# Loop registers set beforehand, the sweep's matrices made by ScalarE in the rounds, the coupling asked for when x has landed, drive's half copies as they come

**Profile.** How to read it: one execution, slowest core, us unless ns; L and a number is a source line. 1 busy time by engine, 2 the same in 40 slices (tenths; PEclk the granted TensorE clock), 3 DMA queues, 4 the chain that set the end, 5 groups by cost and what they waited for, 6 DMA issues and landing times.

```text
span 88.8 us, 1508 instructions; the slowest of 8 cores (85.7 to 88.8 us)
## 1 busy us (share of the span) xinstructions
PE 64.0 (72%) x508; PEld 43.5 (49%) x508; DVE 54.3 (61%) x142; ACT 35.6 (40%) x89; POOL 33.0 (37%) x89
## 2 busy tenths in 40 slices
PE   4999200059999998996069999999894649743940
PEld 4999100059736996661028464755262316523410
DVE  0618008960596889422037358399999999976750
ACT  6019904280134415090064549599870000650000
POOL 7478992019998898999600000000000000000000
PEclk9999995555558996599955599999999999965579
DMA  0499993000000000000000000000000000000033
GB/s 2 34 286 180 291 279 144 0 0 7 0 4 0 0 7 0 0 0 0 0 4 0 0 0 0 7 0 0 0 0 0 0 0 0 0 7 4 0 118 118
DMA packets 1480, 3.31 MB, mean 37 GB/s; under 512 B 320, under 2 KB 448, under 8 KB 1472
## 3 DMA queue, kind: packets, MB, share of 16 engines
q1 hardware_dynamic: 1152, 2.17, 9.9%
q0 software_dynamic: 320, 1.05, 3.8%
HBM read 2.69 MB, written 0.52 MB: 36 GB/s over the span
## 4 chain that ended last, share of the span: by engine, by line
POOL 26%; DVE 25%; PE 19%; issue 11%; DMA 11%; ACT 3%; POOLq 1%; DVEq 0%
DMA near_rows<-table,row 11%; POOL bridge L713 6%; PE bank L605 5%; PE bank L591 4%; POOL p_of_q L695 4%; DVE shift L904 3%; POOL p_end_eye L695 3%; DVE cubic L913 3%; DVE change L963 3%; PE bank L656 2%; POOL coup_half L726 2%; PE bank L610 2%; POOL p_of_p L695 2%; POOL begin_eye L695 2%; DVE drive L741 2%
## 5 line engine op out<-in xcount | busy, mean ns | idle before, releaser
L605 PEld LDWEIGHTS bank<-shift,coup_half 128*128 128x128 f16 x128 | 8.6, 107 | 5.0 <-issue 2.5
L605 PE MATMUL bank<-shift,coup_half 128*128 128x128 f16 x128 | 9.6, 235 | 0.2
L487 PE MATMUL bank<-drive_half,eighth_eye 128*128 128x32 f16 x32 | 2.6, 238 | 9.4 <-ACT drive_half L366 9.4
L479 PE MATMUL bank<-ones 128*128 128x128 f32 x48 | 8.3, 356 | 1.2 <-POOL ones L675 1.2
L479 PEld LDWEIGHTS bank<-ones 128*128 128x128 f32 x48 | 8.1, 269 | 1.2 <-POOL ones L675 1.2
L517 PE MATMUL bank<-drive,eye 128*128 128x512 f32 x8 | 6.0, 868 | 3.0 <-DVE q_end L741 3.0
L487 PEld LDWEIGHTS bank<-drive_half,eighth_eye 128*128 128x128 f16 x32 | 2.2, 126 | 9.5 <-issue 9.5
L591 PE MATMUL bank<-p,minus_eye 128*128 128x512 f32 x4 | 4.1, 1120 | 3.8 <-issue 3.8
L426 ACT ACTIVATE tanh_q<-point 128x512 f32<-128x512 f32 x6 | 3.7, 624 | 4.8 <-DVE point L934 3.4
L458 ACT ACTIVATE norm_tmp<-change 128x1024 f32<-128x1024 f32 x1 | 1.1, 1057 | 10.2 <-DVE change L963 10.2
L713 POOL TENSOR_TENSOR bridge<-bridge,drive_half 128x128 f16<-128x128 f16 x6 | 4.9, 821 | 0.5
(11 more groups left out here) (215 smaller groups left out, 168.5 us busy)
## 6 DMA issues: line engine op xcount, KB each, us to landing
coup<-coupling SPq DMA_DIRECT2D x2, 512.0 KB, 8.2
x_t<-x SPq DMA_DIRECT2D x2, 256.0 KB, 5.2
out<-y SPq DMA_DIRECT2D x2, 256.0 KB, 2.1
eye<-identity SPq DMA_DIRECT2D x1, 64.0 KB, 5.0
near_rows<-table,row POOLq DMA_INDIRECT x4, 8.8
small_t<-small SPq DMA_DIRECT2D x1, 4.0 KB, 2.0
```

The source lines that it names most:

```text
L479: t.matmul(unread, ones[:], ones[:], start=True, stop=True)
L487: t.matmul(of_drive[:, c], eighth_eye[:], drive_half[:, c, eighths(j)], start=c == j == 0, stop=c == NC - 1 and j == L - 1)
L605: m = t.matmul(into[:, c], coup_half[:, j, P * c:P * (c + 1)], shift[:, h, j], start=False, stop=c == j == NC - 1, skip_group_check=k > 0)
```

**Starting point.**

- median of 3 runs: 90.11 us (89.83 to 90.37)
- the profiled execution: 90.67 us, its span 88.8 us (core 2, the slowest; cores 85.7 to 88.8)
- busy in the span: PE 64.0 us (72%), PE weight load 43.5, DVE 54.3 (61%), ACT 35.6 (40%), POOL 33.0 (37%)
- mean granted TensorE clock of the core: 0.827 of full speed
- the chain that ended last, by engine: POOL 26%, DVE 25%, PE 19%, issue 11%, DMA 11%, ACT 3%
- first to last `bridge` sum on POOL (trace): 19.7 to 25.8 us
- ACT, 8 matrices 128x128 `lean_eye` (trace): 1.69 us
- ACT idle before round 3's `tanh_pair` (trace): 1.81 us
- PE, 16 coupling matmuls of block 0, stage 0 and stage 1 (trace): 1.91 and 1.05 us
- PE, fp32 pair 128x512 with `p_kept_eye` (trace): 1.08 us

**Reference program.**

```python
# L0: linear interpolation along the feature axis, at the places of cond (per row, the same for all 256 steps)
x = x + w0 * take(x, i0) + w1 * take(x, i1)
# L1: 256 RK4 steps (DT = 0.01) with q0 = p0 = cond and x as the drive
def derivative(q, p, drive):
    i_couple = tanh(q) @ coupling.T          # 512 x 512
    dq = q - q**3 / 3 - p + drive + i_couple + bias
    dp = 0.08 * (q + 0.7 - 0.8 * p)
q, p = clip(q + DT/6*(dq1+2*dq2+2*dq3+dq4), -20, 20), clip(p + ..., -20, 20)
x = x + q_of_every_step
```

**Patch.** The registers that the loops test are set to 1 before the loop and loaded from `again` at the end of a pass, the `consts_set` waits go to the first users inside the sweep, and `again` is no longer preset. ScalarE makes 16 of the sweep's matrices within rounds 1 and 2; GpSimd makes the other three before the bridge. SP asks for the coupling after both halves of x. ScalarE makes drive's half copies chunk by chunk and splits the coupling's two brief copies around the first tanh of round 0. One of four chunks of the reference sums goes from round 2 to round 3, and there are 32 warm-up matmuls for 24.

```diff
--- before.py
+++ after.py
@@ -94,8 +94,7 @@
 P_REST = sum(a - b for a, b in zip(P_ON_Q, P_HALF))
 
 
-WARM_UP = 24
-ASKED_FIRST = 1
+WARM_UP = 32
 
 
 SWEEP_BOUND = 8e-2
@@ -235,7 +234,7 @@
         brief_ready, half_ready, lean_eyes_ready, p_eye_ready, fill_eyes_ready, bump_eyes_ready, sweep_eyes_ready, share_eyes_ready = (sem(n) for n in (
             "brief_ready", "half_ready", "lean_eyes_ready", "p_eye_ready", "fill_eyes_ready", "bump_eyes_ready", "sweep_eyes_ready", "share_eyes_ready"))
         consts_set, p_begun, y_stored, y_free = (sem(n) for n in ("consts_set", "p_begun", "y_stored", "y_free"))
-        gather_asked, bridged = (sem(n) for n in ("gather_asked", "bridged"))
+        bridged = sem("bridged")
         act_go, pe_go, sp_go = (sem(n) for n in ("act_go", "pe_go", "sp_go"))
         renewed, act_path, pe_path = (sem(n) for n in ("renewed", "act_path", "pe_path"))
 
@@ -290,9 +289,6 @@
 
         sets = [(b, slice(b * NC // SETS, (b + 1) * NC // SETS)) for b in range(SETS)]
 
-        def keep_on(engine):
-            return lambda: engine.value_load(again[0:1, 0:1], min_val=0, max_val=1)
-
         def middle(array, first, count=CELLS):
 
             return array[:, :, first:first + CELL * (count - 1) + 1:CELL]
@@ -320,13 +316,14 @@
             for b, cs in sets:
                 sp.dma_start(x_t[:, cs], x[:, cs]).then_inc(x_loaded[b], 16)
             sp.dma_start(eye[:], identity).then_inc(eye_loaded, 16)
-            sp.wait_ge(gather_asked, 1)
+            sp.wait_ge(x_loaded[SETS - 1], 16)
             for b, cs in sets:
                 sp.dma_start(coup[:, cs], coupling[:, cs]).then_inc(coup_loaded[b], 16)
 
             sp.sem_inc(y_stored, 16 * SETS)
-            sp.wait_ge(consts_set, 2)
-            with sp.While(keep_on(sp)):
+            sp_on = sp.alloc_register("sp_on")
+            sp.reg_mov(sp_on, 1)
+            with sp.While(lambda: sp.snap(sp_on, min_val=0, max_val=1)):
                 sp.sem_inc(sp_entered, 1)
 
                 sp.wait_ge(y_stored, 16 * SETS)
@@ -339,6 +336,7 @@
                 sp.sem_inc(acked, 1)
                 sp.wait_ge(sp_go, 1)
                 sp.sem_inc(sp_go, -1)
+                sp.reg_load(sp_on, again[0:1, 0:1])
             sp.wait_ge(y_stored, 16 * SETS)
 
         @block.scalar
@@ -365,13 +363,23 @@
                 act.wait_ge(drive_ready, 2 * c + 2)
                 a.activation(drive_half[:, c], drive[:, c], ACT.Tanh, scale=1.0 / BOUND_DRIVE).then_inc(drive_half_ready, 1)
 
-            for b, cs in sets:
+            def couple_in_brief(b, cs):
                 act.wait_ge(coup_loaded[b], 16)
                 a.activation(coup_brief[:, cs], coup[:, cs], ACT.Copy).then_inc(brief_ready, 1)
 
+            def scaled_eye(to, scale):
+                return a.activation(to[:], eye[:], ACT.Copy, scale=float(scale))
+
+            drive_in_half(0)
+            drive_in_half(1)
+            couple_in_brief(*sets[0])
+            drive_in_half(2)
             for r in range(ROUNDS_ON_PATH):
                 act.wait_ge(pair_ready, r + 1)
                 a.activation(tanh_pair[:], pair[:, :, 1:], ACT.Tanh, scale=0.5).then_inc(tanh_pair_ready, 1)
+                if r == 0:
+                    couple_in_brief(*sets[1])
+                    drive_in_half(3)
                 if r:
                     act.wait_ge(bend_ready, r)
                 a.activation(squared[:], pair[:, :, 1:], ACT.Square, scale=float(np.sqrt(STEP / 24.0))).then_inc(squared_ready, 1)
@@ -384,14 +392,22 @@
                 a.activation(half_growing[:], squared[:], ACT.Exp, scale=-3.0, bias=half_cell_step[:, 0:1]).then_inc(half_growing_ready, 1)
                 a.activation(growing[:, :, 1:], squared[:], ACT.Exp, scale=-6.0, bias=cell_step_size[:, 0:1]).then_inc(growing_ready, 1)
                 if r == 0:
-                    for c in range(NC):
-                        drive_in_half(c)
                     act.wait_ge(cells_driven, NC)
                     a.activation(twice_lean[:], of_lean, ACT.Copy).then_inc(twice_lean_ready, 1)
                     act.wait_ge(cell_drive_ready, 1)
                     a.activation(by_half(less_sum), halves(of_drive), ACT.Copy, scale=-L * DT).then_inc(less_sum_ready, 1)
                 if r == REFERENCE:
                     a.activation(tanh_ref[:], pair[:, :, 1:], ACT.Tanh, scale=0.5).then_inc(tanh_ref_ready, 1)
+                    for k in range(1, STAGES):
+                        scaled_eye(begin_eye[k - 1], BEGIN if k == 1 else -0.5 * BEGIN if k == 2 else -1.5 * BEGIN)
+                        scaled_eye(p_of_p[k - 1], P_STAGES[k - 1][0] - P_STAGES[k][0])
+                elif r == REFERENCE + 1:
+                    for k in range(1, STAGES):
+                        for i in range(k):
+                            scaled_eye(p_of_q[k - 1][i], P_STAGES[k - 1][1 + i] - P_STAGES[k][1 + i])
+                    for k in range(STAGES):
+                        e = scaled_eye(p_end_eye[k], P_HALF[k])
+                    e.then_inc(sweep_eyes_ready, 1)
             act.wait_ge(ref_summed, 1)
             a.activation(sums_ref[:], of_ref, ACT.Copy).then_inc(ref_ready, 1)
 
@@ -409,8 +425,9 @@
 
 
             act.sem_inc(act_path, 1)
-            act.wait_ge(consts_set, 2)
-            with act.While(keep_on(act)):
+            act_on = act.alloc_register("act_on")
+            act.reg_mov(act_on, 1)
+            with act.While(lambda: act.snap(act_on, min_val=0, max_val=1)):
 
                 act.wait_ge(act_path, 1)
                 act.sem_inc(act_path, -1)
@@ -457,6 +474,7 @@
                 act.wait_ge(change_ready, 1)
                 a.activation(norm_tmp[:], change[:, :, 1:], ACT.Square, scale=1.0 / SWEEP_BOUND).then_inc(norm_step, 1)
                 act.wait_ge(norm_step, 1)
+                act.wait_ge(consts_set, 2)
                 a.activation(fourth[:], norm_tmp[:], ACT.Square, accum_out=tally[:, 0:1]).then_inc(tallied, 1)
                 act.wait_ge(cell_change_ready, 1)
                 a.activation(cell_norm[:], cell_change[0][:, :, 1:], ACT.Square,
@@ -468,6 +486,7 @@
                 act.sem_inc(acked, 1)
                 act.wait_ge(act_go, 1)
                 act.sem_inc(act_go, -1)
+                act.reg_load(act_on, again[0:1, 0:1])
 
         @block.tensor
         def _(pe):
@@ -561,8 +580,9 @@
                     pe.wait_ge(twice_lean_ready, 1)
                     reference_sums(range(1))
                 elif r == 2:
-                    reference_sums(range(1, NC)).then_inc(ref_summed, 1)
+                    reference_sums(range(1, NC - 1))
                 else:
+                    reference_sums(range(NC - 1, NC)).then_inc(ref_summed, 1)
                     pe.wait_ge(p_low_ready, 1)
                     pe.wait_ge(p_part_ready, 1)
                     pe.wait_ge(p_bump_ready, 1)
@@ -575,10 +595,11 @@
                 shares(filled[h], q_part[:, h], True).then_inc(fill_ready, 1)
             for h in range(NB):
                 base_of_reference(h)
-            pe.wait_ge(sweep_eyes_ready, 1)
-
-            pe.wait_ge(consts_set, 2)
-            with pe.While(keep_on(pe)):
+            pe.wait_ge(sweep_eyes_ready, 2)
+
+            pe_on = pe.alloc_register("pe_on")
+            pe.reg_mov(pe_on, 1)
+            with pe.While(lambda: pe.snap(pe_on, min_val=0, max_val=1)):
                 for k in range(STAGES):
                     for h in range(NB):
 
@@ -623,6 +644,7 @@
                     base_of_reference(h)
 
                 pe.wait_ge(p_miss_ready, NB)
+                pe.wait_ge(share_eyes_ready, 1)
                 for j in range(CELL):
                     m = t.matmul(p_sums, twice_eye[:], middle(p_miss, 1 + j), start=j == 0, stop=j == CELL - 1)
                 m.then_inc(p_summed, 1)
@@ -642,7 +664,6 @@
                                 t.matmul(spread[b][:, :, steps(h)], eye_half[:], q[:, cs, after(h)], start=h == 0, stop=False)
 
                 pe.wait_ge(steps_ready, 2)
-                pe.wait_ge(share_eyes_ready, 1)
                 for b, cs in sets:
                     to = spread[b].rearrange("p c (k j) -> p (c k) j", j=CELL)
                     begin = begin_brief[:, cs].rearrange("p c k -> p (c k)").unsqueeze(2)
@@ -662,6 +683,7 @@
                 pe.sem_inc(acked, 1)
                 pe.wait_ge(pe_go, 1)
                 pe.sem_inc(pe_go, -1)
+                pe.reg_load(pe_on, again[0:1, 0:1])
 
         @block.gpsimd
         def _(pool):
@@ -681,15 +703,12 @@
             m.then_inc(ramped, 1)
             in_cell = bridge[:].rearrange("p c (k j) -> p c k j", j=L)
             g.memset(in_cell[:, :, :, 0], 0.0)
-            g.memset(again[:], 1)
             g.memset(left[:], float(SWEEPS))
 
             pool.wait_ge(row_ready, 1)
             for c in range(NC):
                 g.indirect_dma_start(out=near_rows[:, c], out_offset=None, in_=table,
```

(17 more changed lines are left out.)

**Estimate beforehand.** The prediction took the wait for GpSimd's constants, not data, to bound the sweep's start. Pause 4.0, stage 0's clock 2.8 and front 4.0 sum to 10.8 us off 90.1: 79.3 us, range 76.3 to 82.8.

**Outcome.** Change in run time: -7.9%.

The kernel takes 83.08 us (median of 4 runs, 82.38 to 83.81) where the kernel before took 90.24 (4 runs): a ratio of 0.921, 95% interval 0.911 to 0.931. That is 7.2 us, and the forecast had been 10.8; 83.08 lies just above the range of 76.3 to 82.8. Some executions of any of these kernels fall in a slower state of the chip and are left out of ratios and intervals where enough others remain, so a ratio need not be that of the medians beside it.

The account below looks back on a forecast made before the run.

Parts of the forecast that it names:

- The pause ahead of the sweep: Before the sweep's first matmul: the wait for GpSimd's last constant and 1.50 us of issue go, about 4.0 us off.
- The clock of stage 0: First stage of the sweep: without the gap it runs mostly at the high clock level, 2.8 us more off.
- The front: Gather, coupling and drive ahead of the rounds: TensorE starts near 14 to 15 us, rounds 4 to 6 earlier; net 4.0 us.
- 1 to 2 us be given back: Loss within the front's gain: GpSimd's bridge, ScalarE's ten matrices in round 2 and the moved reference sums return 1 to 2 us.
- The 4 to 6 us by which the rounds were to start earlier: Start of the rounds: later coupling request and half copies made as they come bring it 4 to 6 us forward.
- The order of the work: Rival raised after the measurement, no chance given: reference chunk before the filling, bridge or ScalarE's matrices lost the front's gain.
- The coupling's request: Front: asking later frees bandwidth for the gather; the opposite case, coupling several us late, ends near 91 us (slower: 0.03).
- the freed bandwidth that the forecast counted on: Front: the coupling, asked later, leaves bandwidth to the gathered rows, which took 9.87 us beside it.

**Why the prediction was wrong.**

**The pause ahead of the sweep, forecast at 4.0 us: right.** Before, all engines waited for GpSimd's last constant (43.73 us) and then read the flag (1.50 us), while TensorE had been done at about 41.4 (base at 39.57, 1.88 us long; idle for 3.78). Afterwards its first sweep matmul follows that work directly, at 41.1 us. The forecast gave the credit to registers, moved waits and ScalarE's matrices together. The runs show that one of them is enough. With the registers and waits alone the kernel took 83.70 us; with everything but them, 83.32; with both, 83.08; the kernel before, 90.1. GpSimd's work that the sweep's entry wants was done at 38.6 us even where it made all the matrices, and where its constants were early the read of the flag did not show.

**The clock of stage 0, forecast at 2.8 us: right.** The stage ran 6.7 us before, 3.6 after: 3.1 us. The granted clock had been 0.5 there, after TensorE's pause of 3.78 us; without the pause it was 1.0. (The forecast let the low slices begin with the pause; the first of them begins at 44.4 us, near the pause's end.) With registers and waits alone, the first coupling matmuls took 1.05 us for 1.91 in just the same way. The page "TensorE: Matmul & The Clock Gate" of the Trainium skill, in "What's actually happening", describes two states, 1.2 and 2.4 GHz, set by recent activity; these rows agree.

**The front, forecast at a net 4.0 us: this step failed; on the slowest core it gave 0.2 us.** The early part was there. The half copies of the drive reached TensorE at 10.31 us instead of 18.84, and round 1's first coupling matmul began at 23.14 instead of 27.25, 4.1 us earlier. At round 2 the gain was 1.8 us (28.55 for 30.38), though ScalarE's tanh for it began 3.7 us earlier (26.36 for 30.01): TensorE was still at round 1's work. At the last base it was 0.2 (39.36 for 39.57). The forecast let 1 to 2 us be given back, to the bridge, the matrices and the moved chunk of the reference sums. What it left out is that TensorE's clock in the rounds and in the filling is low on most cores, so that 3.9 us were given back. The page of before had shown such a stretch, at 33 to 38 us of the clock's row, and it was read past, since the pause behind it hid its cost.

What shows it: all eight cores run the same program. From round 1's first coupling matmul to the last base TensorE took 11.6 us on each of the two cores whose clock stayed full from there on, 13.3 to 14.6 on five others with a low stretch, and 16.2 on the slowest, whose clock was low from 25 to 28 us and again from 32 to 38. So the low clock cost that core 4.6 us, against nothing on the two beside it. They began the sweep at 35.9 and 37.0 us, the six at 39.2 to 41.1; from there on every core needs 40.6 us, and the time is that of the slowest.

The clock was low in the kernel before too, on all its eight cores, and there the same stretch of work took 12.0 to 13.7 us, 12.3 on its slowest. An estimate from its filling (4.61 us from its first matmul to the base, 3.37 on a core with full clock) puts about 1.2 us or a little more of that down to the clock. So of the 3.9 us about 3 are more low clock than the slowest core had before, and about 1 is other waiting, as the forecast had allowed. The two undisturbed cores are therefore a lucky pair, and not what the front gives by itself: over the eight cores round 1 began 2.3 us earlier on average (25.8 to 23.5) and the last base 1.5 us earlier (38.7 to 37.2). The 4 to 6 us by which the rounds were to start earlier held for round 0 (20.7 to 16.5 on average), and on average no longer for round 1.

An intervention removed the low stretch and did not settle its price. With wide matmuls moved in among the narrow ones of rounds 1 and 2, and 19 fill-in matmuls (on a tile of ones, their results unread) ahead of and among them, no core had a low clock from 29 us to the sweep, and the kernel took 81.78 us, 1.3 less. With 13 fill-in matmuls alone, and the low stretch still on six cores, it took 82.37, which is not told apart. The first had been expected at 79 to 80.5. That the clock accounts for the loss rests on the comparison of cores. Why it falls on one core and not on its neighbour stays open, as does whether the wide matmuls kept it up or the shift in time that they brought.

**The rivals.** The order of the work: with the last reference chunk put back into round 2 the kernel took 82.03 us, so up to 1 us may lie there, with overlapping intervals. The coupling's request: put back to its earlier time it gave 83.25 us, no difference. Asked later, its second half was there at 16.10 us instead of 13.72, while the queues moved only 208 and 162 GB/s in the two slices from 6 to 10 us. Of the freed bandwidth that the forecast counted on only the first gathered rows had much: they were used at 8.6 us instead of 13.5, the last at 16.29 instead of 17.05, and those last ones stand in the chain that ended last. ScalarE's ten matrices in round 2 ended at 29.6 us on the slowest core, before the input of the next tanh was there, and cost it nothing; on the fastest core that tanh began 0.04 us after its input was written.

**The main cause of the measured 7.2 us** is then the removed pause with the clock that it had cost, 3.8 and 3.1 us; registers and waits alone gave 6.4 of them (5.9 by the ratio of 0.934). What the rest of the change adds to that, 0.6 to 1.2 us, is within the overlap of the intervals. The range was too narrow on its upper side because its terms were taken from rows at full clock, though the metric is the slowest of eight cores.

**What to carry to other kernels.**

When a wait is taken away, look at what had been running in its shadow, its clock included: here a stretch of half clock that had cost nothing became the limit. A term worked out for a core in good luck is not the term of the slowest of eight; compare the cores of one execution first, as they are a free experiment. And where two parts of a change attack the same pause, price them as alternatives, not as a sum: each alone gave 83.3 to 83.7 us, both 83.1.

**What the runs showed of the hardware.**

- The granted clock fell while TensorE was never idle: in the slowest core of the run with registers and waits alone, 24 fp32 matmuls of 32 columns followed each other for 3.62 us, and the same 24 had taken 2.81 before. TensorE was busy for 4.00 us of the 4.00 from 29 to 33 us; by single microseconds the clock was 1.00 up to 31, 0.67 to 32 and 0.50 after it. What had run ahead of the fall was such narrow work; what ran ahead of its return was the filling, 512 and 256 columns wide.
- Cores that run the same program within some two microseconds of each other (round 3 began at 29.4 to 31.5 us) differ in it: in one execution six fell to 0.5 and two stayed at 1.0 between 30 and 38 us. The page "TensorE: Matmul & The Clock Gate" of the Trainium skill, in "What's actually happening", says that the activity watch runs free of the kernel's start and that results therefore vary from run to run; the spread over the cores agrees.
- A low clock where TensorE has slack costs little: with it gone from round 0 on seven of eight cores round 3 began 0.7 us earlier on average, and the time (82.37 us) was not told apart from 83.08.
- At a loop's entry with a read of a flag from memory, 1.50 us stood out behind the wait where that wait ended last, and nothing where that wait had ended 10 us earlier.
